# Four triangle layers: full-width variance, its power -1/2 by logarithm and exponential, and T stored by halves

### What does this kernel compute?

```python
xn = layernorm(x)                                   # layers 1 to 3
left  = (xn @ Wl + bl) * sigmoid(xn @ Wlg + blg) * mask
right = (xn @ Wr + br) * sigmoid(xn @ Wrg + brg) * mask
gate  = sigmoid(xn @ Wog + bog)
T     = einsum('bikd,bjkd->bijd', left, right)      # layers 3, 4: over the other axis; layer 3: / N
y     = layernorm(T, ln2_w, ln2_b)                  # over the 64 channels
out   = (y * gate) @ Wout          # layers 1, 3;   layers 2, 4: (y @ Wout) * gate
```

### What does the change do?

In phase_b2 the variance is formed by a 128 x 128 averaging matrix, so that it comes out for every channel and position, in PSUM (128 x 384). ScalarE takes ln(variance + eps) of it and then exp(-0.5 x) in place. The narrow variance, square root, reciprocal, broadcast and transposes go. The centred tile stays in PSUM, in four banks, and is read there by the square and by the normalising product; its copy in SBUF goes. The factor 1/N of one layer goes into its eps. T in DRAM is laid out by halves of the rows, so that a pair of tiles is loaded with one transfer; the 128 x 768 plane is stored in two parts. The turned x is laid out in bands of 8 rows and is stored and gathered so.

```diff
-    turned_dram = nc.dram_tensor("turned_scratch", [2, 2, C, HALF, HALF], F32).ap()
-    t_f32 = nc.dram_tensor("t_scratch", [C, N * N], F32).ap()
+    turned_dram = nc.dram_tensor("turned_scratch", [2 * BANDS, P, BAND * HALF], F32).ap()
+    t_f32 = nc.dram_tensor("t_scratch", [2, C, HALF * N], F32).ap()
...
-                def gather(n, s):
+                def gather(band, s):
                     for h in range(2):
-                        rows = turned_dram[h].rearrange("h2 c j i -> (h2 c) j i")[:, bass.ds(ROWS * n, 2 * ROWS), :]
-                        slot = in_ring[:, s:s + 2, :].rearrange("p a (r i) -> p (a r) i", r=ROWS)
-                        sp.dma_start(slot[:, :, HALF * h:HALF * h + HALF], rows).then_inc(in_loaded[s], 16)
+                        for h2 in range(2):
+                            rows = turned_dram[bass.ds(BANDS * h2 + band, 1), C * h:C * h + C, ROWS * HALF * s:ROWS * HALF * (s + 2)]
+                            slot = in_ring[C * h2:C * h2 + C, s:s + 2, :].rearrange("p a (r i) -> p (a r) i", r=ROWS)
+                            sp.dma_start(slot[:, :, HALF * h:HALF * h + HALF],
+                                         rows.rearrange("b p (r i) -> p (b r) i", i=HALF)).then_inc(in_loaded[s], 16)
...
                     for e in range(2):
-                        sp.dma_start(dram[g, P:N, e::2, :], tail[TAIL * e:TAIL * e + TAIL, :, :])\
+                        sp.dma_start(dram[g, 1, P - HALF:HALF, e::2, :], tail[TAIL * e:TAIL * e + TAIL, :, :])\
                             .then_inc(planes_stored[g % RING], 16)
-                    if l and g < LATE:
-
-                        sp.wait_ge(b1_main, l * GROUPS + g + 1)
+                    sp.wait_ge(b1_main, l * GROUPS + g + 1)
+                    sp.dma_start(dram[g, 1, 0:P - HALF, :, :], main[HALF:P, :, :]).then_inc(planes_stored[g % RING], 16)
...
                 def load_t(n, s):
-                    for h in range(2):
-                        sp.dma_start(t_slots(l, s, 2)[C * h:C * h + C, :, :], t_tiles(l, n)[h, :, :, :])\
-                            .then_inc(t_loaded[s // 2], 16)
+                    sp.dma_start(t_slots(l, s, 2), t_tiles(l, n)).then_inc(t_loaded[s // 2], 16)
...
                     for h2 in range(2):
-                        for h in range(2):
-                            sp.dma_start(*turned_rows(h, h2, 0, ROWS * EARLY)).then_inc(turned_stored[0], 16)
-                    sp.wait_ge(turned_stored[0], 16 * 4)
+                        sp.dma_start(*turned_bands(BANDS * h2, 1)).then_inc(turned_stored[0], 16)
+                    sp.wait_ge(turned_stored[0], 16 * 2)
...
                 def centre(n, i, s):
-                    pe.wait_ge(t_loaded[s // 2], 32 * (l * TURNS + i + 1))
-                    slot_free(pe, b2_sq, base + n - 1)
-                    nc.tensor.matmul(ps[:, s % 2, 0:TILE], w_c, t_slots(l, s)[:, 0, :],
+                    pe.wait_ge(t_loaded[s // 2], 16 * (l * TURNS + i + 1))
+                    slot_free(pe, b2_zn, base + n - RING + 1)
+                    nc.tensor.matmul(ps[:, Z_BANK[s], 0:TILE], w_c, t_slots(l, s)[:, 0, :],
                                      start=True, stop=True).then_inc(b2_z, 1)

                 def variance(n, s):
-                    slot_free(pe, b2_std, base + n - 1)
+                    slot_free(pe, b2_log, base + n - 1)
+                    var = ps[:, 2 + s % 2, 0:TILE]
                     if l == 0:
                         pe.wait_ge(b2_sq, base + n + 1)
-                        for j in range(CHUNKS):
-                            mm = nc.tensor.matmul(ps[:, 6 + s % 2, 2 * j:2 * j + 2],
-                                                  sq[:, s % 2, P * j:P * j + P], k_sel, start=True, stop=True)
-                        mm.then_inc(b2_var, 1)
+                        nc.tensor.matmul(var, k_mean, sq[:, s % 2, :], start=True, stop=True).then_inc(b2_var, 1)
                         return
                     pe.wait_ge(b2_sq_lo, base - TILES + n + 1)
-                    for j in range(CHUNKS):
-                        for part in (sq_high, sq_low):
-                            mm = nc.tensor.matmul(ps[:, 6 + s % 2, 2 * j:2 * j + 2],
-                                                  part[:, s % 2, P * j:P * j + P], sel_bf[:, :],
-                                                  start=part is sq_high, stop=part is sq_low)
-                    mm.then_inc(b2_var, 1)
-
-                def spread(n, s):
-                    pe.wait_ge(b2_rb, base + n + 1)
-                    slot_free(pe, b2_zn, base + n - 1)
-                    for j in range(CHUNKS):
-                        mm = nc.tensor.transpose(ps[:, 2 + s % 2, P * j:P * j + P], rb[:, s % 2, P * j:P * j + P],
-                                                 k_ident)
-                    mm.then_inc(b2_bc, 1)
+                    nc.tensor.matmul(var, mean_bf[:, :], sq_high[:, s % 2, :], start=True, stop=False)
+                    nc.tensor.matmul(var, mean_bf[:, :], sq_low[:, s % 2, :], start=False, stop=True).then_inc(b2_var, 1)
...
-                def centred(n, s):
+                def squared(n, s):
                     act.wait_ge(b2_z, base + n + 1)
-                    slot_free(act, b2_zn, base + n - RING + 1)
                     slot_free(act, b2_var, base + n - 1)
-                    nc.scalar.activation(cen[:, s, :], ps[:, s % 2, 0:TILE], ACT.Copy, scale=T_SCALE[l])\
-                        .then_inc(b2_cen, 1)
-                    nc.scalar.activation(sq[:, s % 2, :], ps[:, s % 2, 0:TILE], ACT.Square, scale=T_SCALE[l])\
-                        .then_inc(b2_sq, 1)
-
-                def deviation(n, s):
+                    nc.scalar.activation(sq[:, s % 2, :], ps[:, Z_BANK[s], 0:TILE], ACT.Square).then_inc(b2_sq, 1)
+
+                def logarithm(n, s):

                     act.wait_ge(b2_var, base + n + 1)
-                    slot_free(act, b2_rstd, base + n - 1)
-                    nc.scalar.activation(ve[:, s % 2, :], ps[:, 6 + s % 2, 0:2 * CHUNKS], ACT.Sqrt,
-                                         bias=eps_col[:, :]).then_inc(b2_std, 1)
-
-                def spread(n, s):
-                    act.wait_ge(b2_rstd, base + n + 1)
-                    slot_free(act, b2_bc, base + n - 1)
-                    nc.scalar.activation(rb[:, s % 2, :].rearrange("p (a c) -> p a c", c=C),
-                                         rstd[:, s % 2, :].rearrange("p (a o) -> p a o", o=1)
-                                         .broadcast_to([P, 2 * CHUNKS, C]), ACT.Copy).then_inc(b2_rb, 1)
+                    slot_free(act, b2_zn, base + n - 1)
+                    nc.scalar.activation(rb[:, s % 2, :], ps[:, 2 + s % 2, 0:TILE], ACT.Ln,
+                                         bias=eps_col[:, l:l + 1]).then_inc(b2_log, 1)
+
+                def inverse(n, s):
+                    act.wait_ge(b2_log, base + n + 1)
+                    nc.scalar.activation(rb[:, s % 2, :], rb[:, s % 2, :], ACT.Exp, scale=-0.5).then_inc(b2_rstd, 1)
...
-                nc.scalar.activation(root_table[:, :], eps_col[:, :], ACT.Sqrt)
+                nc.scalar.preload_act_table_set("natural_log_exp_and_others")
...
-                def inverse(n, s):
-
-                    dve.wait_ge(b2_std, base + n + 1)
-                    slot_free(dve, b2_rb, base + n - 1)
-                    nc.vector.reciprocal(rstd[:, s % 2, :], ve[:, s % 2, :]).then_inc(b2_rstd, 1)
-
                 def normalise(n, s):
-                    dve.wait_ge(b2_bc, base + n + 1)
-                    dve.wait_ge(b2_cen, base + n + 1)
+                    dve.wait_ge(b2_z, base + n + 1)
+                    dve.wait_ge(b2_rstd, base + n + 1)
...
-                    nc.vector.tensor_tensor(xn[:, s % 2, :], ps[:, 2 + s % 2, 0:TILE], cen[:, s, :], ALU.mult)\
+                    nc.vector.tensor_tensor(xn[:, s % 2, :], ps[:, Z_BANK[s], 0:TILE], rb[:, s % 2, :], ALU.mult)\
                         .then_inc(b2_zn, 1)
```

More of the change, by code:

```diff
@@ L38 @@
 PIECES = 6
-EARLY = 4
+BAND = 2 * RING
+BANDS = HALF // BAND
 SUBS = ROWS * TILES
@@ L49 @@
 LN_W, LN_B, GATE_B, LN2_W, LN2_B, OUT_B, NCOL = 0, 1, 2, 3, 4, 5, 6
-K_CENTRE, K_GROUP, K_IDENT, K_SEL, NCONST = 0, 128, 256, 384, 386
+K_CENTRE, K_GROUP, K_IDENT, K_MEAN, K_SEL, NCONST = 0, 128, 256, 384, 512, 514
 HAS_LN = (True, True, True, False)
@@ L58 @@
 T_SCALE = (1.0, 1.0, 1.0 / N, 1.0)
+Z_BANK = (0, 1, 6, 7)
 def build_triangle_layers(nc, x_in, params, consts, mask3_k, mask3_row, x_out):
@@ L63, in build_triangle_layers @@
     gate_dram = nc.dram_tensor("gate_scratch", [TILES, P, TILE], F32).ap()
-    turned_dram = nc.dram_tensor("turned_scratch", [2, 2, C, HALF, HALF], F32).ap()
-    t_f32 = nc.dram_tensor("t_scratch", [C, N * N], F32).ap()
-    t_bf16 = nc.dram_tensor("t_scratch_bf16", [C, N * N], BF16).ap()
+    turned_dram = nc.dram_tensor("turned_scratch", [2 * BANDS, P, BAND * HALF], F32).ap()
+    t_f32 = nc.dram_tensor("t_scratch", [2, C, HALF * N], F32).ap()
```

(118 more changed lines are left out.)

### What did one profiled run look like?

How to read it: one execution, slowest core, us unless ns; L and a number is a source line. 1 busy time by engine, 2 the same in 40 slices (tenths; PEclk the granted TensorE clock), 3 DMA queues, 4 the chain that set the end, 5 groups by cost and what they waited for, 6 DMA issues and landing times. The chain is left out here.

```text
span 1466.6 us, 43428 instructions
## 1 busy us (share of the span) xinstructions
PE 1268.9 (87%) x12854; PEld 769.3 (52%) x12854; DVE 1006.8 (69%) x2880; ACT 932.2 (64%) x2045; POOL 528.5 (36%) x490
## 2 busy tenths in 40 slices
PE   0799998899799998999950999999899788899898
PEld 0455554577454544765530555557555343467564
DVE  6577776388699996219970788852299899921687
ACT  0577775599577774229960788851499677722675
POOL 0355552045455553004530666630055300000355
PEclk9999999999899999999985999999999899999999
DMA  8011113578433332986659455549799544469797
GB/s 286 22 50 52 50 48 97 154 221 253 155 109 107 107 112 73 285 270 188 193 147 222 153 185 165 176 136 299 243 277 282 182 154 150 145 208 312 236 300 251
DMA packets 219684, 258.74 MB, mean 176 GB/s; under 512 B 53984, under 2 KB 208992, under 8 KB 219360
## 3 DMA queue, kind: packets, MB, share of 16 engines
q1 hardware_dynamic: 185504, 227.18, 49.9%
q10 hardware_dynamic: 34112, 30.68, 7.4%
HBM read 139.83 MB, written 117.96 MB: 176 GB/s over the span
## 5 line engine op out<-in xcount | busy, mean ns | idle before, releaser
L1062 DVE SCALAR_TENSOR_TENSOR lr<-ps,mask,act_out 128x128 f32 (+5 forms) x1152 | 278.8, 310 | 52.9 <-ACT act_out L805 46.5
L1232 POOL TENSOR_TENSOR rstd<-ve,half_col 128x6 f32<-128x6 f32 x144 | 190.3, 1322 | 254.8 <-DVE ve L1029 221.1
L1277 POOL TENSOR_TENSOR new_ring<-val,lr 128x384 f32<-128x384 f32 x96 | 103.4, 1077 | 386.6 <-issue 303.1
L568 PE MATMUL ps<-w_parts,val 64*128 64x256 bf16 (+1 forms) x1728 | 199.1, 309 | 18.9 <-DVE lr L1062 18.1
L805 ACT ACTIVATE act_out<-ps 128x384 f32<-128x384 f32 x384 | 176.0, 483 | 50.3 <-PE ps L578 34.1
L1265 POOL TENSOR_TENSOR val<-act_out,gate_ring 128x384 f32<-128x384 f32 x96 | 103.6, 1080 | 225.1 <-ACT act_out L882 186.0
L781 ACT ACTIVATE cen<-ps,gn 128x384 f32<-128x384 f32 x144 | 83.8, 582 | 102.0 <-PE ps L523 99.6
L859 ACT ACTIVATE cen<-ps 128x384 f32<-128x384 f32 x192 | 108.5, 565 | 61.9 <-PE ps L678 61.6
L678 PE MATMUL ps<-in_ring,k 128*128 128x384 f32 x288 | 130.3, 536 | 17.5 <-DMA in_ring<-t_scratch 17.2
L1113 DVE COPY cen<-ps 128x384 f32<-128x384 f32 x48 | 26.8, 558 | 160.6 <-PE ps L636 160.6
L636 PE MATMUL ps<-lr 64*128 64x192 f32 (+3 forms) x896 | 125.5, 330 | 8.8 <-DVE lr L1062 5.2
(11 more groups left out here) (112 smaller groups left out, 2595.5 us busy)
## 6 DMA issues: line engine op xcount, KB each, us to landing
gate_scratch<-gate_ring SPq DMA_DIRECT2D x192, 192.0 KB, 2.3
gate_ring<-gate_scratch SPq DMA_DIRECT2D x96, 384.0 KB, 3.7
lr<-x_scratch SPq DMA_DIRECT2D x72, 384.0 KB, 5.1
in_ring<-t_scratch SPq DMA_DIRECT2D x144, 192.0 KB, 3.4
x_scratch<-new_ring SPq DMA_DIRECT2D x48, 384.0 KB, 3.2
in_ring<-x_scratch SPq DMA_DIRECT2D x96, 192.0 KB, 2.4
lr<-x SPq DMA_DIRECT2D x6, 1536.0 KB, 15.9
t_scratch<-cen SPq DMA_DIRECT2D x96, 96.0 KB, 4.0
```

The costliest lines, as they stand in the source:

```text
L568: mm = nc.tensor.matmul(banks[h][:, :, 0:P], moving(x, s)[half(h), N * r:N * r + P], proj_weights(w, h)[:, 0:2 * P], start=start, stop=sto ...
L1062: ins = nc.vector.scalar_tensor_tensor(out5[:, h, lo // 2:hi // 2, :, m], ps[:, 4 + 2 * r + h, lo:hi].rearrange("p (a e) -> p a e", e=2), ...
L1232: nc.gpsimd.tensor_tensor(rstd[:, s % 2, :], ve[:, s % 2, :], half_col[:, :], ALU.pow)\
```

### What were the times without the change?

| | |
|---|---|
| median of 3 runs | 1471.77 us (1465.33 to 1473.02) |
| profiled execution, time | 1468.82 us |
| its span | 1466.6 us, 43428 instructions |
| busy over the span | PE 1268.9 us (87%), DVE 1006.8 (69%), ACT 932.2 (64%), POOL 528.5 (36%) |
| mean granted TensorE clock | 0.968 |

### Faster or slower?

The kernel now needs 2.9% less time.

The changed kernel takes 1427.22 us (median of 4 runs, 1426.02 to 1429.28) against 1471.74 us before (4 runs): a ratio of 0.9707, 95% interval 0.9677 to 0.9738. The profiled execution's span fell from 1466.6 to 1425.6 us, by 41.0 us. The mean granted clock is 0.972 against 0.968, so the clock does not explain the gain.

What follows compares the result with a forecast made beforehand. It took ScalarE and VectorE to bound the rewritten last stages, with transfers limiting layers 3 and 4. Gains of 6 + 10 + 3 + 4 in layers 2, 1, 3, 4 and 3 outside sum to 26 us: 1447 us, range 1430 to 1463.

Steps and rivals of the forecast that it cites:

- The turn between layers 2 and 3: Storing and gathering the turned x, outside the last stages: two wide stores per part instead of four, 3 us, little certainty.
- The doubled gathers: Around the turn between layers 2 and 3: the doubled gathers stay hidden, so no cost was counted.
- The last stages: The rewritten stages of layers 1 to 4: gains of 10, 6, 3 and 4 us, set by ScalarE and VectorE per tile.
- Layer 1: Last stage of layer 1: tile falls from 1.9 to about 1.7 us, 10 us gained, unless transfers stop it first.
- layer 2: Last stage of layer 2: about 2.0 us a tile ends near 1.9, 48 x 0.12 = 6 us gained.
- layer 3: Last stage of layer 3: DMA engines already at 94% soon limit it; 0.07 x 48 = 3 us gained.
- layer 4: Last stage of layer 4: TensorE about 0.2 us a tile cheaper, but reloads keep most of it; 4 us gained.
- ScalarE's tile: Layer 2's last stage: 0.99 us removed, logarithm and exponential added at 2 x 0.42, leaving 1.88 us a tile.
- The reload of T: Layer 4's last stage: 4.97 us from issue to landing, several times in the chain of waits, keeping most of TensorE's saving.
- the extra stores of T's planes stay hidden: Storing the plane rows of T in two parts: the extra stores stay hidden, so no cost was counted.
- TensorE stays below ScalarE and VectorE, and its clock holds: Last stages: TensorE swaps three transposes and tiny matmuls for one wide product, stays below both engines; its clock should hold.
- The way to the other side: Rival: no shared table or longer logarithm and exponential, finer stores and gathers cost 10 to 15 us; about 1485 us; slower 0.06.

### Why was the prediction partly right and, in its largest step, wrong?

The forecast was faster by about 25 us, 1447 us in a range of 1430 to 1463; measured were 1427.22 us, 44.5 us less than before and below the range.

**The turn between layers 2 and 3: mis-sized by a factor of eight, and the main cause of the outcome.** The forecast counted 3 us, without a working, for all outside the last stages, which is above all the storing of the turned tensor in two wide transfers a part in place of four on 64 partitions. The stretch between layers 2 and 3 gave 23.5 us, of 41.0 us by which the profiled span fell in all. The 9.4 MB leave while the compute engines wait for them, at 237 GB/s before and 401 GB/s after; the time from the last residual add to the first write of left and right fell from 62.7 to 38.3 us. With the turned tensor's part of the change put alone into the kernel before, it took 0.9836 of its time, 24 us less, and that stretch 37.3 us. Most of it comes from the number of partitions in one transfer: with the new layout kept and each store cut at partition 64, the rate was 224 to 243 GB/s again, the stretch 56.6 us and the kernel 1469.15 us; with stores on 128 partitions and no bands at all, in packets of 30 KB, it was 412 GB/s, 43.3 us and 1452.82 us. So of some 25 us in that stretch, wide stores give 19 (62.7 to 43.3 with long runs, 56.6 to 37.3 with bands), and the bands give 6.

The trace before had this row: a full DMA share at 237 GB/s from 770 to 780 us, while the first slice of the profile's page, where x is loaded on 128 partitions, shows 286 GB/s at a share of only 0.84. The forecast named the idle engines of that stretch but did not read the rate. The Trainium skill, "SBUF — State Buffer", section "Door 1: The DMA port swizzle", states that partitions 0 to 63 reach only 8 of 16 ports, with an asymptote of about 218 GB/s against 436 for all 128. The traces here show the same step, but 1.7 times and not twofold (237 and 401 GB/s). The Trainium skill, "SBUF — State Buffer", section "Can I just issue two DMAs to hit both halves?", says that two transfers on the two halves serialise; the trace agrees. The four late stores of before, all issued between 757.5 and 761.6 us, landed one after the other, at 771.3, 781.6, 792.3 and 802.8 us, 2.1 MB each; in the change 4.2 MB landed in 12.0 us (764.8 to 776.8). So a single store on 64 partitions is slow by itself, and it isn't their number that costs.

**The bands themselves: a second, smaller effect, 6 us, not in the forecast.** Bands lay each 8 rows of a partition in a run of their own, 3 KB long. Stores in packets of about 30 KB hold up the early part on the other queue: it landed after 17.1 us with long runs and after 4.7 us with bands, and the stretch was 43.3 against 37.3 us. On 64 partitions it was 23.6 us with long runs and 9.8 us with bands. By the Trainium skill, "DMA: Bandwidth & Descriptors", section "Queues, rings and completion order", a DMA engine drains a whole packet of one queue before it turns to the next; these landings agree. The doubled gathers, which the forecast held to stay hidden, cost nothing that shows: the first write of left and right follows the landing of the last store by 15.4 us before and by 9.4 us after.

**The last stages: right in sum by luck, 22.4 us against 23.** Layer 1 gave 8.1 us (forecast 10), layer 2 5.6 (6), layer 3 2.5 (3), layer 4 6.2 (4). The sum of such stages varied by 6 us between executions where nothing in them was changed, so the close match proves little. The forecast counted what a tile saves, times 48. Tiles pay from the first residual add to the last, and there the stages gained 5.9, 3.9, 1.7 and 4.6 us, 16.1 in sum; the other 6.3 us came from a start that the forecast had not counted, as a shorter chain of engines leads from the first centring to the first residual add (10.8 to 8.6, 9.8 to 8.1, 12.1 to 11.3 and 9.6 to 8.0 us).

In layer 2 ScalarE and VectorE did set the pace (70.00 and 69.96 us busy of 70 from 665 us), but ScalarE's tile was priced too low: forecast to fall from 2.03 to 1.88 us, it fell to 1.96. Logarithm and exponential, priced like the broadcast copy at 0.42 us from start to start, took 0.46 and 0.41, and the square now takes 0.42 instead of 0.37. In layer 1 the tile was forecast to fall from 1.9 to 1.7 us; ScalarE's went from 1.92 to 1.85. It was already busy all the time there, and exchanged three instructions of 0.95 us in all (centred copy 0.37, root 0.15, broadcast copy 0.43) for two of 0.88 (logarithm 0.46, exponential 0.42). The forecast's own price of 0.84 for the two would have left 1.81, not 1.7. So at full pace both layers save 0.07 us a tile, where 0.12 and 0.2 were forecast; the rest of what they gave came at their starts and ends.

The reload of T kept holding layer 4, at 5.28 us from issue to landing in one such place. The sum has two parts besides: with T stored and loaded as before, the last stages were 17.2 us shorter than before. The change has another 5.2, of which the 4.2 in layer 4 stand clear of the spread between executions (1.2 us there); the forecast had laid nothing there to T's wide load.

**That the extra stores of T's planes stay hidden: wrong in layer 1.** There SyncE needs 1.93 us for three stores a group where TensorE needs about 1.7 us; the stage grew from 34.0 to 40.5 us. With T laid out as before it took 35.0 us. In layers 2 to 4, whose product stages take 72 us or more, the extra stores did stay hidden (75.5 and 74.4, 72.9 and 73.0, 72.0 and 72.0 us). In sum T by halves is neutral: the changed kernel takes 1427.51 us without it.

**TensorE stays below ScalarE and VectorE, and its clock holds: the second is right, the first in part.** The clock stayed at 1.00 in the last stages although TensorE was busy less (8.74 us of 10 in a stretch of layer 3). But TensorE was no slack engine before the change (9.94 to 9.96 us of 10 in layers 1 and 2, beside ScalarE's 10.00), and after it TensorE is still busier than VectorE in layer 1 (64.59 against 58.86 us of 70) and than both in layer 4 (67.33 against 61.10 and 58.19 us of 75), where it stands in the chain of waits with the reloads.

**The way to the other side did not come about.** The forecast's rival had logarithm and exponential without a common table, and 10 to 15 us lost by finer stores and gathers around the turn. No table load fell inside a last stage, and that stretch became 24.4 us shorter.

### What carries over to other kernels?

Where the compute engines wait for a bulk transfer, read GB/s and not the DMA share, and compare it with the fastest transfer of the same page: 237 at a full share against 286 at a share of 0.84 says that something holds it back. Give one transfer all 128 partitions; two on 64 each for the same bytes moved at 237 GB/s here, one on 128 at 401. Count what each issue costs the issuing queue (about 0.6 us for the stores here) before one transfer is split into two in a short stage.

### What did the runs show of the hardware that was not expected?

- Stores from SBUF to DRAM on 64 partitions ran at 224 to 245 GB/s and on 128 partitions at 393 to 414 GB/s (465 in one window, where packets of 30 KB ended), with the DMA share between 0.97 and 1.09 in all these windows.
- Size of packets (3 KB or 30 KB) made no difference to that rate, but a nearly fourfold one (4.7 against 17.1 us) to how soon a small transfer on the other queue landed.
- A logarithm on 128 x 384 f32 from PSUM takes ScalarE 0.46 to 0.47 us from start to start and an exponential from SBUF 0.40 to 0.42; the copies of the kernel before took 0.42 (broadcast) and 0.43 (centred).
